# Row-wise gain on a 16384 x 4096 matrix: who copies the two parameter rows to all partitions

### Which function is being tuned?

```python
xa = X @ alphas
val = X * xa[:, None]
return val + bias + X
```

### What was edited?

GpSimd copies partition 0 to all partitions, once for alphas and once for bias, each in a single instruction; TensorE is no longer used, and ScalarE makes no copies. The two rows are staged in the same slot, now in alternating pieces of 256 elements (1 KB). Bias lies in SBUF, and the thrown-away products go to PSUM. VectorE waits for alphas ahead of the first dot and for bias ahead of the second, as before.

```diff
-        alphas_row = x[SLOTS - 1][0:1, 0:D]
-        bias_row = x[SLOTS - 1][0:1, D:2 * D]
-        bias_all = ctx.enter_context(nc.psum_tensor("bias_all", [P, D], fp32))
+        bias_all = sb("bias_all", [P, D])
+        products = ctx.enter_context(nc.psum_tensor("products", [P, D], fp32))
+        STAGE = SLOTS - 1
+        staged = x[STAGE][0:1, :].rearrange("p (k c d) -> p k c d", c=2, d=PIECE)
...
-            sp.wait_ge(bias_spread, BANKS)
-            load(SLOTS - 1, SLOTS - 1)
+            sp.wait_ge(alphas_spread, 1)
+            sp.wait_ge(bias_spread, 1)
+            load(STAGE, STAGE)
...
-        @block.tensor
-        def _(pe):
-            pe.wait_ge(ones_set, 1)
-            pe.wait_ge(row_loaded[0], 16)
-            for b in range(BANKS):
-                c = slice(b * BANK, (b + 1) * BANK)
-                nc.tensor.matmul(bias_all[:, c], ones[:], alphas_row[:, c],
-                                 start=True, stop=True).then_inc(alphas_spread, 1)
-            pe.wait_ge(row_loaded[1], 16)
-            for b in range(BANKS):
-                c = slice(b * BANK, (b + 1) * BANK)
-                pe.wait_ge(alphas_copied, b + 1)
-                nc.tensor.matmul(bias_all[:, c], ones[:], bias_row[:, c],
-                                 start=True, stop=True).then_inc(bias_spread, 1)
+        @block.gpsimd
+        def _(pool):
+            pool.wait_ge(alphas_staged, 16)
+            nc.gpsimd.partition_broadcast(alphas_all[:].rearrange("p (k d) -> p k d", d=PIECE), staged[:, :, 0, :],
+                                          channels=P).then_inc(alphas_spread, 1)
+            pool.wait_ge(bias_staged, 16)
+            nc.gpsimd.partition_broadcast(bias_all[:].rearrange("p (k d) -> p k d", d=PIECE), staged[:, :, 1, :],
+                                          channels=P).then_inc(bias_spread, 1)
...
-            nc.vector.memset(ones[:], 1.0).then_inc(ones_set, 1)
-            dve.wait_ge(alphas_copied, BANKS)
             dve.wait_ge(x_loaded[0], 16)
-            take_dot(0, 0, None)
-            dve.wait_ge(bias_spread, BANKS)
-            take_dot(0, 1, 1)
...
+            dve.wait_ge(alphas_spread, 1)
+            rows(0, 0, fresh=True)
...
-            act.dma_start(alphas_row.rearrange("o (k d) -> o k d", k=SPRAY), alphas_dram).then_inc(row_loaded[0], 16)
-            act.dma_start(bias_row.rearrange("o (k d) -> o k d", k=SPRAY), bias_dram).then_inc(row_loaded[1], 16)
-            for b in range(BANKS):
-                c = slice(b * BANK, (b + 1) * BANK)
-                act.wait_ge(alphas_spread, b + 1)
-                nc.scalar.copy(alphas_all[:, c], bias_all[:, c]).then_inc(alphas_copied, 1)
+            act.dma_start(staged[:, :, 0, :], alphas_dram).then_inc(alphas_staged, 16)
+            act.dma_start(staged[:, :, 1, :], bias_dram).then_inc(bias_staged, 16)
```

More of the change, by code:

```diff
@@ L107, in scale, with rows @@
                                                ).then_inc(scaled, 1)
-            nc.vector.memset(ones[:], 1.0).then_inc(ones_set, 1)
-            dve.wait_ge(alphas_copied, BANKS)
-            dve.wait_ge(x_loaded[0], 16)
-            take_dot(0, 0, None)
-            dve.wait_ge(bias_spread, BANKS)
-            take_dot(0, 1, 1)
[L115 to L122, removed]
+            def rows(first, s, fresh=False):
+                take_dot(s, 0, None if fresh else first)
+                if fresh:
+                    dve.wait_ge(bias_spread, 1)
                 for j in range(R):
@@ L127, in rows @@
                     scale(s, j)
+            dve.wait_ge(x_loaded[0], 16)
+            dve.wait_ge(alphas_spread, 1)
+            rows(0, 0, fresh=True)
             for s in range(1, SLOTS):
```

23 lines of the change are left out of this document (9 added, 14 removed).

### What did one profiled run look like?

The page is one execution under the profiler, slowest core; times in us unless marked ns, Lnnn a source line. Parts: engine busy times, 40 slices in busy tenths (PEclk is TensorE's granted clock), DMA queues, the critical chain, the costliest instruction groups (busy, mean ns, idle before and its releaser), DMA issues.

```text
span 1248.5 us, 1348 instructions
## 1 busy us (share of the span) xinstructions
PE 27.6 (2%) x32; PEld 10.5 (1%) x32; DVE 1128.2 (90%) x385; ACT 31.9 (3%) x137; POOL 0.2 (0%) x4
## 2 busy tenths in 40 slices
PE   8000000000000000000000000000000000000000
PEld 3000000000000000000000000000000000000000
DVE  1999999999999898988989889898898998988984
ACT  1000000000000000000000000000000000000000
POOL 0000000000000000000000000000000000000000
DMA  9999999999999999999999999999999999999998
GB/s 403 404 418 428 431 436 430 436 433 434 434 430 436 433 435 429 435 435 433 435 430 434 435 431 436 430 435 434 433 436 429 435 435 433 435 429 436 433 435 387
DMA packets 18438, 536.93 MB, mean 430 GB/s; under 512 B 2050, under 2 KB 2050, under 8 KB 2050
## 3 DMA queue, kind: packets, MB, share of 16 engines
q1 hardware_dynamic: 9216, 268.44, 50.0%
q10 hardware_dynamic: 9220, 268.47, 49.9%
HBM read 268.47 MB, written 268.44 MB: 430 GB/s over the span
## 4 chain that ended last, share of the span: by engine, by line
another core or an unknown queue 62%; DVE 16%; issue 10%; DMA 6%; PE 2%; SPq 1%; DVEq 0%; ACTq 0%
DVE products L98 9%; DVE x L106 7%; DMA out_y<-x 4%; DMA x<-in_r_X 2%; SPq L63 1%; PE bias_all L83 1%; PE bias_all L89 1%; DVEq L28 0%; DMA x<-in_L_rec_alphas 0%; SPq L69 0%; DVEq L96 0%; DVEq L132 0%; ACTq L146 0%
## 5 line engine op out<-in xcount | busy, mean ns | idle before, releaser
L98 DVE SCALAR_TENSOR_TENSOR products<-x,alphas_all 128x4096 f32<-128x4096 f32 x128 | 566.2, 4424 | 101.5 <-DMA x<-in_r_X 73.8
L106 DVE SCALAR_TENSOR_TENSOR x<-x,gain,bias_all 128x4096 f32<-128x4096 f32 x128 | 567.5, 4475 | 0.0
L143 ACT ACTIVATE gain<-dot 128x1 f32<-128x1 f32 x128 | 26.0, 203 | 1178.2 <-DVE products L98 1178.2
L83 PE MATMUL bias_all<-x,ones 1*128 1x512 f32 x16 | 14.0, 1064 | 3.2 <-DMA x<-in_L_rec_alphas 3.2
L89 PE MATMUL bias_all<-x,ones 1*128 1x512 f32 x16 | 13.9, 1056 | 0.0
L98 DVE DVE_READ_ACCUMULATOR products<-x,alphas_all 128x1 f32 x128 | 10.5, 82 | 0.0
L89 PEld LDWEIGHTS bias_all<-x,ones 1*128 1x128 f32 x16 | 5.3, 332 | 8.3 <-issue 7.8
L83 PEld LDWEIGHTS bias_all<-x,ones 1*128 1x128 f32 x16 | 5.1, 328 | 10.5 <-issue 10.5
L153 ACT COPY alphas_all<-bias_all 128x512 f32<-128x512 f32 x8 | 4.7, 585 | 10.3 <-PE bias_all L83 10.3
L153 ACT ACT_TABLE_LOAD x1 | 1.3, 1283 | 1.6 <-PEq L179 1.6
L109 DVE MEMSET ones<- 1x128 f32 x1 | 0.2, 165 | 0.8 <-PEq L179 0.8
## 6 DMA issues: line engine op xcount, KB each, us to landing
x<-in_r_X SPq DMA_DIRECT2D x64, 4096.0 KB, 25.9
out_y<-x ACTq DMA_DIRECT2D x64, 4096.0 KB, 52.4
x<-in_L_rec_alphas ACTq DMA_DIRECT2D x1, 16.0 KB
x<-in_L_rec_bias ACTq DMA_DIRECT2D x1, 16.0 KB
```

The costliest lines, as they stand in the source:

```text
L83: nc.tensor.matmul(bias_all[:, c], ones[:], alphas_row[:, c], start=True, stop=True).then_inc(alphas_spread, 1)
L98: nc.vector.scalar_tensor_tensor(products[:], x[s][:, j * D:(j + 1) * D], 1.0, alphas_all[:], ALU.mult, ALU.mult, accum_out=dot[:, k:k + 1 ...
L106: nc.vector.scalar_tensor_tensor(row, row, gain[:, k:k + 1], bias_all[:], ALU.mult, ALU.add).then_inc(scaled, 1)
L143: nc.scalar.activation(gain[:, k:k + 1], dot[:, k:k + 1], ACT.Copy, bias=1.0).then_inc(gain_ready, 1)
```

### What were the times without the change?

| | |
|---|---|
| median of 3 runs | 1250.51 us (1250.31 to 1250.52) |
| the profiled execution | 1250.3 us, span 1248.5 us |
| VectorE busy | 1128.2 us (90%) |
| TensorE busy | 27.6 us (2%) |
| ScalarE busy | 31.9 us (3%) |
| GpSimd busy | 0.2 us |
| transfers | 536.93 MB, 430 GB/s over the span |

### What happened to the run time?

The edit hardly moved the run time (-0.24%).

The changed kernel takes 1247.6 us (median of 8 executions) against 1250.45 us for the kernel before: a ratio of 0.9976, 95% interval 0.9968 to 0.9985, or 2.85 us less. The profiled execution took 1247.54 us, its span 1245.7 us. In the experiments, ratios and their intervals leave out two single executions (1272.41 and 1271.38 us) that took over 1.5% longer than the fastest of the same kernel; the medians count them.

What follows compares the result with a forecast made beforehand. The prediction took transfers at 433 GB/s to bound the kernel outside the start, hiding VectorE's changes. Of 3.6 us lost at the start, about 2.9 us would come back, giving 1247.6 us, range 1245.4 to 1250.9 us.

Steps and rivals of the forecast that it cites:

- the load queue that runs dry: At the start, the sixth load waits for the first store; transfers at 395 and 397 GB/s from 38 to 80 us.
- The step from 3.6 to 2.9 us: At the start: of the 3.6 us lost, most comes back with a first store 14 us earlier, about 2.9 us.
- The two passes: VectorE's steady passes, 4475 ns touching PSUM and 4424 ns not, should trade places; four, near 17.8 us, stay hidden below 19.4 us.
- the sum: Start timing: alphas by 8 to 14 us, bias by 12 to 18, first dot about 12, first store near 30.
- A quicker start gives back at most 3.6 us: At the start, 42 us from 38 to 80 us run below 433 GB/s; the 3.6 us lost is the most recoverable.
- the slow side: Broadcasts last until 50 us, first store at 63 us, load queue empty about 10 us: near 1260 us; chance of slower 0.11.

### Why was the prediction right, and which of its steps failed?

**The main cause is the first store.** The kernel is bound by its transfers (433 GB/s in the steady part, before and after). Before, the first store went out at 44.1 us, so the sixth load, which needs the first store's slot, was issued at 63 us, about 5 us after the fifth had landed (issued at 30.9 us, 27.1 us to land). From 54 to 64 us only 0.03 MB were loaded; after the change it was 2.16 MB. The store alone kept the full rate until about 62 us; then the engines stood idle for 1.1 us on average, and the packets that followed took 1.3 us more per engine than usual. From 60 to 80 us the changed kernel moves 1.12 MB more, 2.6 us at 433 GB/s, of the 2.85 us measured. With the changed kernel's broadcasts delayed until its first store left at 44.5 us, the loads stopped again and it took 1250.97 us. With the old placement kept and the first store at 34.0 us the kernel took 1247.4 us. So it is the time of the first store and not the placement; and with the fifth load alone held back to about 30 us, the changed kernel stayed at 1247.57 us.

**What the prediction had right.** It named the load queue that runs dry, a loss of 3.6 us at most (the rate from 38 to 80 us against 433 GB/s), and a gain of 2.9 us. The step from 3.6 to 2.9 us had no working: from 38 to 80 us the changed kernel moves 1.61 MB more, all of the 3.6 us, and before 38 us it moves 0.49 MB less, or 1.1 us. It priced a broadcast by a VectorE pass at 4.4 us, and the broadcast measured 4.3 us. Alphas (8 to 14 us forecast) were in place at 12.6 us and bias (12 to 18 us) at 16.8 us.

**The two passes did not trade places.** The prediction let the pass with a PSUM operand be the dearer. The dot product into PSUM takes 4433 ns in the median (4424 ns into SBUF in the mean), and the scale pass without PSUM takes 4480 ns (4475 with it). The difference of 50 ns belongs to the pass, not to where its operands lie. It was hidden in any case.

**The first store was 4 us later than forecast, for two reasons that the sum lacked.** First, VectorE could start at 13.75 us, when block 0 landed, not at about 12. Second, the first dot took 7.20 us, because it ran against the broadcast of bias (12.50 to 16.80 us): 16.80 plus 4.43 us is 21.23 us, and the dot ended at 20.95 us, so it did almost nothing until the broadcast was done. With both rows staged side by side, the broadcasts were over at 12.0 us and the same dot took 4.43 us. The Trainium skill, page "SBUF — State Buffer", section "SBUF: two separate sides", says that VectorE and GpSimd share one pair of ports as an exclusive lock, and that a VectorE operation with two SBUF inputs and a GpSimd operation that reads SBUF shut each other out for a whole instruction; the trace agrees, with 2.8 us of delay in 3.0 us of overlap. The broadcasts overlapped the dot only because alphas landed so late: 7.5 us after issue in 1 KB pieces that alternate with bias, against a broadcast that could begin at 2.8 us with the rows side by side.

**"A quicker start gives back at most 3.6 us" was the step that failed, and it did not show.** The prediction took a start as early as it could get for a gain, and forecast a first store near 30 us. With the rows staged side by side, the first dot undisturbed and the first store at 31.5 us, the changed kernel took 1254.02 us and the kernel with the old placement 1255.26 us. With the first store of the latter held to 34.0 us it took 1247.4 us. So an earlier start cost 6.4 us (against the changed kernel) and 7.9 us in place of a gain.

What both traces of the early start show is one late DMA engine. A load or store lands in 16 parts and counts with the last. With the old placement and the first store at 31.6 us, the last part of a load was 0.9 us behind the other 15 at 33 us, fell further behind through the run, and was 9.4 us behind at the end: 15 parts of the last load had landed by 1212.9 us, the sixteenth at 1222.3 us. VectorE began the last block only then, the other 15 engines ran out of stores at about 1234 us, and from 1230 to 1240 us the transfers ran at 131 GB/s. With the first store at 34.0 us the last part was 0.8 us behind, at 1211.2 us, and they ran at 433 GB/s. Where the packets of the trace are joined end to start, those of 32 KB took 9.4 us more in sum than at 1213 ns each on one engine, and 1.3 to 2.7 us more on the other 15; with the first store at 34.0 us it was 3.7 us at most.

More loads were in flight too, as the median landing times of both early starts say: 36.4 us for loads (28.1 in the changed kernel), 42.8 and 42.9 us for stores (50.2). That is not what ran the end dry: with the old placement and the early start, 15 of the 16 parts of the last load took 27.2 us to land, in the changed kernel 27.8 us.

So the two surprises, a first dot that began late and was stretched, put the first store at a time that is not too early. That is luck: the number came out right to 0.1 us in part because two errors of the sum met a third.

**The forecast of the slow side was too small.** It put a first store at 63 us at 1260 us. With the changed kernel's broadcasts delayed until the first store went out at 65.8 us, it took 1269.5 us. The sum had counted the idle queue before the first store and left out the refill: from 64 to 80 us 301 GB/s, from 80 to 120 us 390 GB/s, together 8.9 us.

What stays open: at 31.5 us some executions still took 1247.4 us (3 of 12 and 1 of 12), and only executions of 1253.81 and 1254.98 us were profiled, so it is not shown what sets those apart. Nor is it shown why an earlier first store lets one engine fall behind. No time was tried between 31.5 and 34.0 us, and no first store before 32 us with the rows spread over all engines.

### What carries over to other kernels?

In a loop over slots that is bound by its transfers, the start can cost time long after it. Here a first store that went out too late (44 us) left both queues empty for a moment; the stop and the slow packets behind it cost 2.85 us once. One that went out too early (31.5 us) mostly cost 6 to 8 us at the end, because one of 16 DMA engines had fallen 9 us behind and the last block waited for it. Try more than one start time and do not take the earliest for the best; read the rate of the last 20 us, and where it drops, see whether a single engine (6% of the DMA share) is what is still at work.

### What did the hardware show that was not expected?

- A row of 16 KB loaded in 16 pieces with gaps between them landed 7.5 us after its issue; as one contiguous row it was ready for a broadcast that began 2.8 to 3.4 us into the span. The trace of the pieces has 16 packets of 1 KB, the first at 6.0 us; that of the contiguous row one packet of 16 KB, at 1.7 us. The store queue, which carries these rows, shows 9280 packets with the pieces and 9220 without.
- One DMA engine can fall behind the other 15 for a whole run: 0.9 us at 33 us, 9.4 us at 1222 us, where the last block waited for it and 7.0 us of transfers were lost.
- A broadcast that GpSimd runs from SBUF to SBUF held a VectorE pass with two SBUF inputs for almost all of the overlap (7.20 instead of 4.43 us), though that pass wrote to PSUM.
- Reading the accumulator after a dot product took 141 ns with the products in PSUM and 82 ns with them in SBUF.
